# A vision tower on one core: the first norm's steps skewed further, the first attention one step earlier, the MLP weights' split moved forward

### What is the reference?

```python
K = 2.0 * einsum('chn,hnl->chl', C * B, exp(log(dA) * arange(256))).real      # 16 x 256 x 256 tokens
h = h + attn(layernorm(h));  h = h + tree(layernorm(h))
# attn(x):
h = layer_norm(x, norm1_g, norm1_b);  qkv = h @ qkv_w.T                       # 16 heads of 16
q = elu(q) + 1;  k = elu(k) + 1
kv = einsum('bhnd,bhne->bhde', k, v);  ksum = k.sum(2)
z = 1 / (einsum('bhnd,bhd->bhn', q, ksum) + 1e-6)
x = x + (einsum('bhnd,bhde->bhne', q, kv) * z) @ proj_w.T + proj_b
h = gelu(layer_norm(x, norm2_g, norm2_b) @ fc1_w.T + fc1_b);  x = x + h @ fc2_w.T + fc2_b
# tree(x): 255 gates sigmoid((x Wq^T) routers^T), 256 leaf probabilities, @ leaf_values, @ Wout^T + Wout_b
```

### What does the change do?

On all engines a step now begins with the transposes of step `s + 1` (TensorE), `y_high(s + 1)` (ScalarE) and `y_low(s + 1)` (VectorE), ahead of q of step `s` (in a step interleaved with a chunk, VectorE has the chunk's products before it, ScalarE the copy of its tokens). VectorE makes `xh` of step `s + 2`, not `s + 1`, in step `s`; statistics are taken up to four steps ahead or by the list `STATS`, from buffers that now have a place for every step; the tokens of the second half are loaded by the same rule as before, those of the first one step earlier. In the looped chunks ScalarE makes the tables of the next chunk before it copies the tokens of this one out, and the operands after. The attention of group 0 begins after step 11 in place of step 12, with the chain over the last five steps, and the splits of fc2 (VectorE's subtractions) and of fc1 (ScalarE's copies and VectorE's subtractions) stand one step earlier. The matmuls and the elementwise work are the same in number and size.

```diff
@@ -41,7 +41,8 @@
...
 SINGLE = 10
-SPREAD = STEPS - 4
+SPREAD = STEPS - 5
+STATS = {5: (8,), 6: (9,), 7: (10, 11), 8: (12,), 9: (13,), 10: (14,), 11: (15,)}
 LEVELS = 8
@@ -143,9 +144,9 @@
...
         xh = sb("xh", [P, TT, D])
-        bst1 = sb("bst1", [P, 2, 2, 6])
-        mv1 = sb("mv1", [P, 2, 2, 2])
-        pst1 = sb("pst1", [P, 2, 4, 2])
+        bst1 = sb("bst1", [P, STEPS, 2, 6])
+        mv1 = sb("mv1", [P, STEPS, 2, 2])
+        pst1 = sb("pst1", [P, STEPS, 4, 2])
         tables_at = cursor[0]
@@ -371,15 +372,15 @@
...
                 sp.wait_ge(h0st[par], CREDIT + 16 * (PAIRS // 2))
-            load_h0(0)
-            load_h0(1)
-            load_h0(2)
+            for s in range(4):
+                load_h0(s)
             load_c(FIRST // 2, FIRST % 2)
...
                     load_c((n + 2) // 2, (n + 2) % 2)
-                load_h0(n - SINGLE + 2)
+                if n - SINGLE + 3 < GROUPS:
+                    load_h0(n - SINGLE + 3)
                 if n > FIRST:
@@ -505,10 +505,15 @@
...
             rotate(SINGLE // 2, 0)
-            for n in range(SINGLE, CHUNKS):
-                if n + 1 < CHUNKS:
-                    rotate((n + 1) // 2, (n + 1) % 2)
-                scales(n - FIRST + 2)
+            rotate(SINGLE // 2, 1)
+            scales(0)
+            pool.wait_ge(xh1, CREDIT + 4)
+            rotate(FIRST // 2, 0)
+            scales(1)
+            scales(2)
+            for n in range(FIRST, CHUNKS - 1):
+                rotate((n + 1) // 2, (n + 1) % 2)
+                scales(n - FIRST + 3)
             for s in range(CHUNKS - FIRST + 2, STEPS):
@@ -727,6 +732,12 @@
...
+            def next_opened(it, par):
+                paired_tables(it + 1, par)
+                closed(it, par)
+                paired_operands(it + 1, par)
+                m_unshifted(it + 1, par)
+
             def closed(it, par):
@@ -739,23 +750,21 @@
...
                 for par in range(2):
-                    opened(it + 1, par)
-                    closed(it, par)
+                    next_opened(it, par)
             tables(SINGLE)
+            closed(SINGLE // 2 - 1, 0)
             operands(SINGLE)
-            closed(SINGLE // 2 - 1, 0)
+            closed(SINGLE // 2 - 1, 1)
             operands(SINGLE + 1)
-            closed(SINGLE // 2 - 1, 1)
             tables(SINGLE + 1)
...
                 token_row(n - 1)
+                y_high(s + 1)
+                if s >= 0:
+                    q_parts(s)
                 if n + 1 < CHUNKS:
                     operands(n + 1)
-                if s >= 0:
-                    q_parts(s)
-                y_high(s + 1)
-                if n + 1 < CHUNKS:
                     tables(n + 1)
@@ -780,12 +789,11 @@
...
             step(CHUNKS - FIRST + 3)
+            act.activation(fc1h[:, 0, :], fc1raw[:, 0, :], ACT.Copy, scale=nrm[:, 2, 0:1]).then_inc(act_set, 1)
             step(GROUPS)
-            act.activation(fc1h[:, 0, :], fc1raw[:, 0, :], ACT.Copy, scale=nrm[:, 2, 0:1]).then_inc(act_set, 1)
+            act.activation(fc1h[:, 1, :], fc1raw[:, 1, :], ACT.Copy, scale=nrm[:, 2, 1:2]).then_inc(act_set, 1)
             step(GROUPS + 1)
-            act.activation(fc1h[:, 1, :], fc1raw[:, 1, :], ACT.Copy, scale=nrm[:, 2, 1:2]).then_inc(act_set, 1)
             step(GROUPS + 2)
-            step(GROUPS + 3)
...
             def high(dst, b, made, g, used, uses, done):
@@ -860,11 +868,12 @@
...
             step(SPREAD + 2)
-            q_parts(SPREAD + 3)
-            kv_parts(SPREAD + 3, 0)
+            step(SPREAD + 3)
             normalize(xh2, x2, pst2, 0, v2done, attT, 1, xh2done)
-            kv_parts(SPREAD + 3, 1)
+            q_parts(SPREAD + 4)
+            kv_parts(SPREAD + 4, 0)
             high(lambda k: x2Th[:, 0, k, :], 2, x2T, 0, f1mm, 0, x2Thd)
+            kv_parts(SPREAD + 4, 1)
             for k in range(2):
@@ -1054,12 +1063,11 @@
             def norm1_stats(s):
...
                 dve.wait_ge(h0ld[s], 16)
-                dve.wait_ge(xh1, CREDIT + 4 * (s - 1))
                 for i in range(2):
-                    dve.bn_stats(bst1[:, s % 2, i, :], tile(s, i)).then_inc(st1, 1)
+                    dve.bn_stats(bst1[:, s, i, :], tile(s, i)).then_inc(st1, 1)
                 dve.wait_ge(st1, CREDIT + 4 * s + 2)
                 for i in range(2):
-                    dve.bn_aggr(mv1[:, s % 2, i, :], bst1[:, s % 2, i, :]).then_inc(st1, 1)
+                    dve.bn_aggr(mv1[:, s, i, :], bst1[:, s, i, :]).then_inc(st1, 1)
...
             def norm1_apply(s):
@@ -1108,46 +1116,55 @@
...
-            for n in range(SINGLE, CHUNKS):
+            products(SINGLE, 7)
+            product_sums(SINGLE, SINGLE % 2)
+            norm1_stats(0)
+            one = ones[:, 0:1].unsqueeze(1)
+            link(dve.tensor_copy(vt[:, :, :, P], one.to_broadcast([P, 2, KD])))
+            link(dve.tensor_copy(vt0[:, :, :, P], one.to_broadcast([P, B, KD])))
+            dve.wait_ge(act_set, 1)
+            tt(qkvl[:, :, :], qkvraw[:, :, :], qkvh[:, :, :].bitcast(F32), ALU.subtract)
+            dve.wait_ge(ld_const, 16 * 6)
+            dve.wait_ge(b1copied, 1)
+            tt(fc1bias[:, :], fc1bias[:, :], b1add[:, :], ALU.add)
+            assert count[0] == DVE_ALL
+            norm1_apply(0)
+            norm1_stats(1)
+            products(SINGLE + 1, 7)
+            product_sums(SINGLE + 1, 1)
+            norm1_stats(2)
+            y_low(0)
+            norm1_stats(3)
+            norm1_apply(1)
+            for n in range(FIRST, CHUNKS):
                 s = n - FIRST
-                if s + 1 >= 0:
-                    norm1_apply(s + 1)
                 products(n, 7)
-                if s >= 0:
-                    q_elu(s)
                 product_sums(n, n % 2)
-                norm1_stats(s + 2)
-                if s + 2 == 0:
-                    one = ones[:, 0:1].unsqueeze(1)
-                    link(dve.tensor_copy(vt[:, :, :, P], one.to_broadcast([P, 2, KD])))
-                    link(dve.tensor_copy(vt0[:, :, :, P], one.to_broadcast([P, B, KD])))
-                if s + 2 == 1:
-                    dve.wait_ge(act_set, 1)
-                    tt(qkvl[:, :, :], qkvraw[:, :, :], qkvh[:, :, :].bitcast(F32), ALU.subtract)
-                    dve.wait_ge(ld_const, 16 * 6)
-                    dve.wait_ge(b1copied, 1)
-                    tt(fc1bias[:, :], fc1bias[:, :], b1add[:, :], ALU.add)
-                    assert count[0] == DVE_ALL
-                if s + 1 >= 0:
-                    y_low(s + 1)
-                if s >= 0:
-                    k_elu(s, 0)
-                    k_elu(s, 1)
+                y_low(s + 1)
+                q_elu(s)
+                norm1_apply(s + 2)
+                if s + 4 < GROUPS:
+                    norm1_stats(s + 4)
+                k_elu(s, 0)
+                k_elu(s, 1)
...
             def step(s):
                 if s + 1 < STEPS:
-                    norm1_apply(s + 1)
+                    y_low(s + 1)
                 q_elu(s)
...
                     kv_mask(image(s - 1, 0))
-                if s + 1 < STEPS:
-                    y_low(s + 1)
+                if s + 2 < STEPS:
+                    norm1_apply(s + 2)
                 k_elu(s, 0)
-                if s + 2 < STEPS:
-                    norm1_stats(s + 2)
                 if s > GROUPS:
                     kv_mask(image(s - 1, 1))
+                if s > 5:
+                    for x in STATS.get(s, ()):
+                        norm1_stats(x)
                 k_elu(s, 1)
+                if s == 5:
+                    norm1_stats(STATS[5][0])
@@ -1158,17 +1175,16 @@
...
             step(CHUNKS - FIRST + 2)
-            step(CHUNKS - FIRST + 3)
             dve.wait_ge(act_set, 5)
...
                 tt(fc2l[:, w, :], fc2raw[:, w, :], fc2h[:, w, :].bitcast(F32), ALU.subtract)
-                step(GROUPS + j)
+                step(CHUNKS - FIRST + 3 + j)
             for k in range(KD):
...
                                               fc1h[:, k, :].bitcast(F32), ALU.mult, ALU.subtract))
-                step(GROUPS + 2 + k)
+                step(GROUPS + 1 + k)
             assert count[0] == DVE_W2, count[0]
@@ -1327,14 +1343,15 @@
...
             residual2(0, 2)
-            q_elu(SPREAD + 3)
-            kv_mask(image(SPREAD + 2, 0))
-            k_elu(SPREAD + 3, 0)
-            kv_mask(image(SPREAD + 2, 1))
-            k_elu(SPREAD + 3, 1)
+            step(SPREAD + 3)
+            q_elu(SPREAD + 4)
+            kv_mask(image(SPREAD + 3, 0))
+            k_elu(SPREAD + 4, 0)
             low(lambda k: x2Tl[:, 0, k, :], lambda k: x2Th[:, 0, k, :], 2, f1mm, 0, x2Thd, 0, x2Tld)
-            kv_mask(image(SPREAD + 3, 0))
             kv_mask(image(SPREAD + 3, 1))
+            k_elu(SPREAD + 4, 1)
+            kv_mask(image(SPREAD + 4, 0))
+            kv_mask(image(SPREAD + 4, 1))
             for k in range(2):
@@ -1530,22 +1547,21 @@
...
                     pe.wait_ge(dve_set, DVE_ALL)
```

(25 more changed lines are left out.)

### Where does the old version spend its time?

One profiled execution on the slowest core, in us unless ns is written; L12 is line 12 of the kernel. 1 busy time (PEld: TensorE's weight loads), 2 busy tenths in 40 slices (PEclk: granted clock), 3 DMA queues, 4 the chain that ended last, 5 costly groups with the idle time before them and its releaser, 6 DMA issues.

```text
span 534.8 us, 11443 instructions
## 1 busy us (share of the span) xinstructions
PE 442.4 (83%) x3808; PEld 403.4 (75%) x3808; DVE 366.6 (69%) x867; ACT 292.2 (55%) x604; POOL 193.8 (36%) x187
## 2 busy tenths in 40 slices
PE   0076654988758998799999999999999999998983
PEld 0066654876647888688898898998998998988973
DVE  5999989996657776543747658657567566575674
ACT  3815543757566574465635744754564465366540
POOL 0597996342122212151440620810712514406110
PEclk9997997899899999999999999999999999999997
DMA  4624673425312320010100200201102001001001
GB/s 119 209 86 110 162 202 84 107 83 147 97 53 66 92 96 21 21 39 1 41 2 0 79 0 0 78 0 41 37 0 78 0 0 39 0 0 40 2 16 64
DMA packets 39872, 30.95 MB, mean 58 GB/s; under 512 B 19489, under 2 KB 35233, under 8 KB 39841
## 3 DMA queue, kind: packets, MB, share of 16 engines
q1 hardware_dynamic: 29280, 27.81, 17.2%
q10 hardware_dynamic: 10560, 2.75, 2.3%
HBM read 17.97 MB, written 12.58 MB: 57 GB/s over the span
## 4 chain that ended last, share of the span: by engine, by line
PE 54%; DVE 10%; ACT 3%; issue 3%; POOL 1%; DVEq 0%; POOLq 0%; ACTq 0%
PE PS L307 15%; PE PS L309 15%; PE PS L308 15%; PE PS L1457 5%; PE PS L1568 3%; DVE lTl L1203 1%; DVE xh L1070 1%; PE PS L1466 1%; DVE outb L1263 1%; PE PS L1499 1%; DVE bst L1209 1%; ACT lTh L795 1%; DVE x L1224 0%; DVE fc1l L1169 0%; DVE gl L1232 0%
## 5 line engine op out<-in xcount | busy, mean ns | idle before, releaser
L1232 DVE TENSOR_TENSOR gl<-PS,gh 128x512 fp32r<-128x512 f32 x56 | 38.7, 691 | 62.8 <-ACT gh L803 35.0
L800 ACT ACTIVATE PS<-PS,fc1bias 128x512 f32<-128x512 f32 x56 | 36.7, 655 | 75.3 <-PE PS L309 74.4
L307 PE MATMUL PS<-fc2h,gh 128*128 128x256 f32 x256 | 73.7, 288 | 2.9 <-DVE gl L1232 1.5
L309 PE MATMUL PS<-fc2l,gh 128*128 128x256 f32 x256 | 71.5, 279 | 0.0
L308 PE MATMUL PS<-fc2h,gl 128*128 128x256 f32 x256 | 71.4, 279 | 0.0
L529 POOL TENSOR_SCALAR pst<-mv 128x4 f32<-128x4 f32 x15 | 3.6, 243 | 179.4 <-DVE pst L1216 179.4
L307 PE MATMUL PS<-x2Th,fc1h 128*128 (+2 forms) x144 | 54.6, 379 | 1.5 <-DVE kvm L1108 1.5
L307 PEld LDWEIGHTS PS<-fc2h,gh 128*128 128x128 f32 x256 | 48.0, 188 | 7.0 <-DVE pst L1216 1.6
L308 PE MATMUL PS<-x2Th,fc1l 128*128 (+2 forms) x144 | 53.0, 368 | 0.0
L309 PE MATMUL PS<-x2Tl,fc1h 128*128 (+2 forms) x144 | 52.9, 367 | 0.0
L308 PEld LDWEIGHTS PS<-fc2h,gl 128*128 128x128 f32 x256 | 48.2, 188 | 1.0
(11 more groups left out here) (232 smaller groups left out, 1457.3 us busy)
## 6 DMA issues: line engine op xcount, KB each, us to landing
h<-h_scratch SPq DMA_DIRECT2D x16, 256.0 KB, 3.5
q_scratch<-qe SPq DMA_DIRECT2D x16, 256.0 KB, 2.4
qf<-q_scratch SPq DMA_DIRECT2D x16, 256.0 KB, 3.0
out_tokens<-outb SPq DMA_DIRECT2D x16, 256.0 KB, 2.3
h_scratch<-tokev ACTq DMA_DIRECT2D x10, 256.0 KB, 3.2
craw<-in_c_ri SPq DMA_DIRECT2D x16, 128.0 KB, 2.6
craw<-in_c_ri SPq DMA_DIRECT2D x32, 64.0 KB, 2.4
h_scratch<-tokev SPq DMA_DIRECT2D x6, 256.0 KB, 2.8
```

The lines of the kernel that those rows point to most:

```text
L307: pe.matmul(dst, ah, bh, start=start, stop=False, **kw)
L309: return pe.matmul(dst, ah, bl, start=False, stop=stop, **kw)
L800: act.activation(bank(j % 2), bank(j % 2), ACT.Gelu, bias=fc1bias[:, j:j + 1]).then_inc(gact, 1)
L1232: dve.tensor_tensor(gl[:, j % 2, :], bank(j % 2), gh[:, j % 2, :].bitcast(F32), ALU.subtract).then_inc(gldone, 1)
```

### How fast was the old version?

| what | value |
|---|---|
| time, median of 3 runs | 540.69 us (537.18 to 541.02) |
| profiled execution, its own time | 536.7 us |
| span of the profiled execution | 534.8 us |
| mean granted TensorE clock | 0.971 |
| PE busy | 442.4 us (83%) |
| DVE busy | 366.6 us (69%) |
| ACT busy | 292.2 us (55%) |
| POOL busy | 193.8 us (36%) |
| chain that ended last | PE 54%, DVE 10%, ACT 3%, issue 3%, POOL 1% |

### What was expected?

It took VectorE as the bound up to about 130 us, then engines waiting for each other in turn. 12.5 us (`xh` wait), 1 us (clock) and 1 us (attention) gave 540.7 - 14.5 = 526.2 us, range 517 to 536 us.

### What happened to the run time?

Run time went down by 4.2%.

| | before | changed |
|---|---|---|
| median of 4 runs each, side by side | 539.09 us | 516.32 us (516.03 to 517.14) |
| ratio, 95% interval | | 0.958 (0.9534 to 0.9626) |
| span of the profiled execution | 534.8 us | 514.3 us |
| last copy of tokens in the chunk loop (chunk 9) | 75.9 us | 75.5 us |
| last copy of tokens (chunk 15) | 125.2 us | 118.2 us |

The kernel is faster by 22.8 us. The executions of the kernel before lie between 536.5 and 541.3 us, and its median moves between 537.4 and 539.1 us from one series to another, so the gain reads as 21 to 23 us. The last three lines, read from the first and last starts of the tiles `tokev` and `x2Th`, say where: 0.4 us up to chunk 9, 7.0 - 0.4 = 6.6 us in chunks 10 to 15, 20.5 - 7.0 = 13.5 us from there to the first fc1, and nothing behind it (309.2 us to the end in both).

The account below looks back on a forecast made before the run.

Parts of the forecast that it names:

- the earlier attention: End of the steps, 221 to 231 us: of 2.97 us of idle time, the earlier first attention should recover another 1 us.
- The chunks, where it failed: Up to about 130 us: VectorE nearly full (14.98 of 16.30 us), its work left the same by the change; no gain taken.
- The 8.9 us that it set aside: TensorE's 3 waits for the instruction behind `xh`, mostly where VectorE is full: 8.9 us, nothing taken for them.
- The wait for `xh` in the steps: TensorE's transposes of the next step: 15.7 us in 10 waits should go with `xh` a step ahead; 12.5 us taken.
- The clock's part: Clock at 0.83 and 0.90 in two of three idle windows; with TensorE kept busy about 1 us comes back.
- The rival: Earlier fc2 and fc1 splits and reordered first chunks make TensorE wait for `yl` or `M`, clock drops: some 547 us; chance 0.05.
- the sum of 14.5 us: Whole kernel: gains from the `xh` wait, clock and earlier attention together, 540.7 - 14.5 = 526.2 us.

### Why was the prediction right about the side and wrong about the size?

The main cause of the outcome: about nine of the 21 to 23 us that the kernel gained came from the chunk stage (up to about 120 us, where the tokens are made), in which VectorE's stream is the limit and in which `xh`, the normed tokens, an instruction that reads and writes only SBUF, no longer meets GpSimd's products `Wa` and `Wb`; nine to eleven came from making `xh` a step ahead in the steps behind the chunks; one to three from the earlier attention. With the new chunk stage alone, everything behind it in the old order, the kernel took 528.25 us (before: 537.42), with the new steps too 519.26, with the earlier attention too 516.32.

- **The chunks, where it failed.** The prediction said that up to 130 us VectorE is nearly full, that the change leaves it the same work, and took nothing for that stretch. VectorE was the limit, as said. But a full engine is not an engine at its fastest: its busy time held 7.3 us too much, as three pairs of `xh` took 3.0 to 3.2 us and not 0.73, each one ending with a product of GpSimd. The work stayed the same in number and size, and its busy time over the whole run fell by 8.4 us, 8.3 of them in `xh`. The tokens of the last chunk came 7.0 us earlier. One row of the trace of the kernel before would have told, with the shortest, median and longest of the 32 `xh` in ns:

```profile
L1070 DVE TENSOR_SCALAR xh<-h,mv,pst x32: 401/411/1658, 80.2 to 206.1; 128x256 f32<-128x256 f32 x32
```

- **The 8.9 us that it set aside were the sign of it.** It took nothing for TensorE's 8.9 us in three waits for `mr`, the instruction right behind `xh`, since they fall where VectorE is full. They do; and each of the three (4.7, 1.9 and 2.3 us) stands right behind one of the three long pairs. With GpSimd held back alone, one such wait of 2.4 us was left in the chunks (while those for `M` and `Wb` grew by 3.6 us); in the changed kernel, one of 3.8 us.
- **That it was the collision** is shown from both sides. In the kernel before, with GpSimd made to wait for `xh` and nothing else touched, the pairs in the chunks took 0.74 us and the kernel 532.94 us against 537.89. In the changed kernel, with GpSimd's one such wait removed, one pair took 3.02 us again and the kernel 518.69 us against 516.32. By the Trainium skill, in "Advanced Engine Details and Errata" under VectorE Performance Modes, VectorE's second SBUF port is shared with GpSimd, and instructions that use both ports and GpSimd's block each other; "GPSIMD Engine Reference", under Specifications, adds VectorE's instructions with two SBUF inputs. The traces agree: `xh` (one SBUF input, and its output in SBUF) went from 0.41 to 1.6 us, and an elementwise step on q with two SBUF inputs from 0.68 to 1.81 us, while subtractions and products with an operand in PSUM took 0.68 and 1.09 us beside the same GpSimd instructions. No row says in which mode `xh` ran.
- **But the collision is not all of the chunk stage.** Held back behind `xh`, GpSimd gave 5.0 us, and held back behind the step on q as well only 3.0 us, since it then met other SBUF instructions or was late with the scales (VectorE idle for 1.55 us before each `xh` in place of 0.64). In the new order GpSimd's products run beside VectorE's PSUM readers and the scales are made a step ahead; VectorE's round is 6.8 us a chunk, where it was 7.3 to 9.8, and with this stage alone the kernel gained 9.2 us. About 3 us of what the trace of that kernel shows appear behind the chunks, 2.6 of them as shorter waits of TensorE for `xh`; why these are shorter stays open.
- **The wait for `xh` in the steps: right, but another came in its place.** The prediction took 12.5 us (four fifths of 15.7 us in ten waits) and 1 us of clock. The 15.7 us lay in the steps behind the chunks alone, so that its reason for leaving out a fifth, VectorE's pace in the steps laid over chunks, touched none of them. What is left there, for `xh` and `mr`, is 4.0 us: 11.7 us went. But 4.5 us of waits for the operands of the sums over k and v are new, which it did not count. Undoing only the order of the steps cost 10.8 us, and the wait for `xh` in the steps was 15.7 us again; with the attention late in both, the step order is worth 9.0 us (528.25 against 519.26). The clock's part, on the other side, was larger than said: with the same matmuls, TensorE's busy time in the steps fell by 3.2 us at a granted clock of 1.00 and not 0.97 of the 2.4 GHz level, after its idle time had shrunk from 18.8 to 8.5 us.
- **The earlier attention**, predicted at 1 us, measured 2.9 us in the new step order, of which 2.1 us lie ahead of the first fc1 and the rest behind it, where the clock of that execution was lower for 20 us near its end. In the old step order it measured 1.1 us, which is within the spread of the runs.
- **The rival**, that the splits packed one step earlier would make TensorE wait for `yl` (the low part of the normed tokens) or `M` (VectorE's products in the chunks) as long as for `xh`, did not come: the wait for `M` stayed at 10.1 us where it was 9.9, and no wait for `yl` shows among TensorE's.

So the sum of 14.5 us held a correct mechanism for the steps and the attention (predicted 14.5, measured about 12), and lacked the term of the chunks, 9.2 us.

### What carries over to other kernels?

Before writing "this engine is full, so nothing is to be had here", compare the shortest, the median and the longest instance of its instructions: here a fourfold spread at equal size was busy time spent waiting on something shared. Where GpSimd and VectorE both work, put VectorE's PSUM readers beside GpSimd's long instructions and try to have its SBUF-only ones elsewhere; a wait added to GpSimd can pay (5.0 us here), but it moved the collision to the next SBUF instruction. In streams that run in order, an operand made one step ahead of its consumer is worth the waits that it ends (11.7 us here), less those that come up behind them (4.5 us), and a little clock.

### What did the runs show of the hardware?

- A VectorE instruction of 0.41 us that met a GpSimd instruction of 1.6 us took up to 1.66 us: it ended within 0.2 us of GpSimd's, and the next one with the next. Seen in three pairs in the chunks of the kernel before, in none of the changed one, and in one after a single wait was removed. The step on q with two SBUF inputs took 1.81 us and ended 0.48 us behind GpSimd's. It goes both ways: GpSimd's 0.2 us scale took 1.63 us beside VectorE's 1.72 us subtraction of two SBUF tensors:

```profile
87.45 1.72 DVE L962 TENSOR_TENSOR qkvl<-qkvraw,qkvh 128x1536 fp32r<-128x1536 f32 x1
87.62 1.63 POOL L494 TENSOR_SCALAR pst<-mv 128x2 f32<-128x2 f32 x1 [4.50 <-DVE mv L1062]
```

- The statistics (one SBUF input, 0.74 us a pair) kept that length beside GpSimd's products, though they too read SBUF: in the kernel before, with GpSimd's products held behind the step on q, a pair from 101.92 us on took 0.74 us beside a product from 101.17 to 102.79 us.
- Executions of nearly the same groups' turns differed by up to 2.2 us (309.2 to 311.4 us from the first fc1 to the end), where the clock near their end was granted at 1.00 in one and 0.91 in the other over the same 20 us. The runs do not show what decides it, so a difference of 1 or 2 us between two kernels is best checked at the place where the change acts.
